# Fused self-attention block and pooled multi-head attention: an opening with fewer fill columns, the last image's end in two halves, another order on every engine

## What was changed

The parts are these.

1. WARM is (512, 128) instead of (512, 512, 256), and the fill of 256 columns behind weights_1 is gone.
2. Image 0's f and g are read by ACT in two copies; images 1, 2 and 3 by DVE in one addition each (before: ACT read image 2).
3. weights_2 is w3 alone; the two products of one column are weights_c, in a bank and with a semaphore of their own.
4. Image 3 ends in two halves of 128 pixels: each half of attend_1 has its own semaphore, the half s = 1 comes first; transposition, reciprocal, division, copy, conv_1, result and store are done for each half. The half 0 is copied by DVE and stored by SP, the half 1 is copied and stored by ACT.
5. Image 1's result goes over ACT and POOL (copy_res, add_residual), and DVE norms it; image 2's copy is on ACT, and ACT stores image 2.
6. Images 0 and 3 are pooled over POOL's rows; the mean of image 0 is made on DVE.
7. The banks of nearly all products and the lists of all engines are others; SP's too.

```diff
-WARM = (512, 512, 256)
+WARM = (512, 128)
...
-WOW_BANK, W3_BANK = 7, 7
-FG_BY = ("dve", "dve", "act", "dve")
+WOW_BANK, W3_BANK, C_BANK = 4, 7, 5
+HALVED = (3,)
+FG_BY = ("act", "dve", "dve", "dve")
...
-POOL_ON = ("dve", "dve", "dve", "dve")
+POOL_ON = ("pool", "dve", "dve", "pool")
...
             def weights_2():
-                mm(bk[:, W3_BANK, w3_at], p_("wh_t", slice(0, DH)), wow[0:DH, :], start=True, stop=True)
-                mm(bk[:, W3_BANK, c_at], p_("wc1"), p_("bo"), start=True, stop=False)
-                mm(bk[:, W3_BANK, c_at], wow[0:DH, :], p_("bh", slice(0, DH)), start=False, stop=True).then_inc(w3_ps, 1)
+                mm(bk[:, W3_BANK, w3_at], p_("wh_t", slice(0, DH)), wow[0:DH, :], start=True, stop=True).then_inc(w3_ps, 1)
+
+            def weights_c():
+                mm(bk[:, C_BANK, c_at], p_("wc1"), p_("bo"), start=True, stop=False)
+                mm(bk[:, C_BANK, c_at], wow[0:DH, :], p_("bh", slice(0, DH)), start=False, stop=True).then_inc(c_ps, 1)
...
             weights_1()
-            fill(256)
-            pe.wait_ge(fg_dve, 1)
+            pe.wait_ge(g_act, 1)
             scores_0(0)
             pe.wait_ge(wow_kept, 1)
             weights_2()
+            weights_c()
...
+            def turn_o_half(b, s):
+                rows = o_rows[:, b].rearrange("n (s i) e d -> n s (i e d)", s=S2)
+                turn(bk[:, OC_HALF_BANK[s][b], 0:P], rows[:, s], ident).then_inc(oc_half_ps[s], 1)
+
+            def conv_1_half(b, s):
+                mm(bk[:, RES_HALF_BANK[s][b], 0:P], l_("wo1"), o_cols[:, b, s * P:(s + 1) * P], start=True,
+                   stop=True).then_inc(res_half_ps[s], 1)
...
+            def turn_o_half(b, s):
+                bank = (O_BANK, O2_BANK)[s][b]
+                v.transpose(o_px[:, b, :, s * I:(s + 1) * I].rearrange("n e k r -> n e (k r)"),
+                            bk[:, bank:bank + E, s * P:(s + 1) * P]).then_inc(o_half_turned[s], 1)
...
+            def result_half(b, s):
+                v.scalar_tensor_tensor(out=res[:, b, s * P:(s + 1) * P].rearrange("c (h w) -> c h w", w=W),
+                                       in0=bk[:, RES_HALF_BANK[s][b], 0:P].rearrange("c (h w) -> c h w", w=W), scalar=l_("bo1"),
+                                       in1=y[:, b, s * PH:(s + 1) * PH, 0:W], op0=ALU.add, op1=ALU.add).then_inc(res_half_made[s], 1)
...
 # POOL
             gp.tensor_tensor(rstd[:], var_eps[:], neg_half[:], ALU.pow).then_inc(rstd_ready, 1)
+            pool.wait_ge(prep_in, 16)
+            weights_sum()
+            pool.wait_ge(c_kept, 1)
+            batch_norm()
+            pool.wait_ge(rsum0_ready[0], 1)
+            norm_0(0, 0)
             pool.wait_ge(rsum0_ready[1], 1)
             norm_0(0, 1)
-            weights_sum()
-            batch_norm()
-            norm_0(0, 0)
...
 # SP
             store_v(0)
+            load_v(0)
             sp.wait_ge(v_biased, 2)
             store_v(1)
-            load_v(0)
-            load_v(1)
             sp.wait_ge(v_biased, 3)
             store_v(2)
+            load_v(1)
             load_v(2)
```

More of the change, by code:

```diff
@@ L423, in attend_1 @@
             def attend_1(b, s):
+                bank = O2_BANK[b] if b in HALVED and s == 1 else O_BANK[b]
                 for j in range(J):
@@ L478, in _ @@
             pe.wait_ge(v0_kept["dve"], 1)
-            conv_x(0)
+            values_0(1)
             pe.wait_ge(exp0_done[1], 2)
             scores_0(2)
-            pe.wait_ge(p0_normed[0]["pool"], 1)
+            pe.wait_ge(pt0_kept[0]["dve"], 1)
+            values_0(2)
+            pe.wait_ge(pt0_kept[1]["act"], 1)
+            conv_p(0)
+            pe.wait_ge(p0_normed[0]["pool"], 2)
+            turn_0(1, 0)
             pe.wait_ge(v0_kept["dve"], 2)
-            turn_0(0, 0)
-            pe.wait_ge(pt0_kept[1]["act"], 1)
@@ L530, in _ @@
-            pe.wait_ge(v0_kept["act"], 2)
-            conv_x(3)
-            pe.wait_ge(xp_summed, 3)
-            project_v(2)
[L534 to L538, removed]
+            pe.wait_ge(late_in, 16)
+            pe.wait_ge(y_kept, 1)
+            queries(0)
+            pe.wait_ge(p0_normed[1]["dve"], 1)
+            pe.wait_ge(pt0_kept[1]["act"], 2)
+            turn_0(2, 1)
@@ new lines, in _ @@
+            conv_p(1)
+            pe.wait_ge(pt0_kept[1]["dve"], 1)
+            values_0(3)
+            turn_0(2, 0)
+            pe.wait_ge(q_copied, 1)
+            conv_x(2)
+            pe.wait_ge(xp_made["dve"], 1)
+            pe.wait_ge(y_kept, 2)
+            project_k(0)
+            pe.wait_ge(p0_normed[0]["dve"], 2)
+            turn_0(3, 0)
+            pe.wait_ge(p0_normed[1]["dve"], 2)
+            turn_0(3, 1)
+            pe.wait_ge(v0_kept["act"], 1)
+            project_v(0)
@@ new lines, in _ @@
+            pe.wait_ge(pt0_kept[0]["act"], 2)
+            conv_p(2)
+            queries(1)
+            pe.wait_ge(q_biased, 1)
+            pe.wait_ge(pt0_kept[0]["act"], 3)
+            pe.wait_ge(keys_made, 1)
+            scores_1(0)
+            pe.wait_ge(y_kept, 3)
+            conv_x(3)
+            pe.wait_ge(xp_made["pool"], 1)
+            pe.wait_ge(q_copied, 2)
+            project_k(1)
+            conv_p(3)
+            pe.wait_ge(max1_ready, 1)
+            pe.wait_ge(xp_made["pool"], 2)
@@ L719, in _ @@
             copy_res(0)
-            act.wait_ge(oc_ps, 4)
-            keep_oc(3)
-            act.wait_ge(res_made["dve"], 3)
-            store(3)
+            act.wait_ge(oc_ps, 3)
+            keep_oc(2)
+            act.wait_ge(res_ps, 2)
+            copy_res(1)
+            act.wait_ge(oc_half_ps[1], 1)
+            keep_oc_half(3, 1)
+            act.wait_ge(res_made["dve"], 1)
+            store(2)
+            act.wait_ge(res_half_made[1], 1)
+            store_half(3, 1)
         @block.vector
@@ L850, in _ @@
             max_0(2)
[L851 to L852 removed]
+            dve.wait_ge(v0_ps, 3)
+            keep_v0(2)
             dve.wait_ge(exp0_done[0], 3)
             rsum_0(2, 0)
[L855 to L856 removed]
             dve.wait_ge(exp0_done[1], 3)
@@ L923, in _ @@
             rsum_1(2)
-            dve.wait_ge(o_ps, 4)
-            turn_o(3)
-            dve.wait_ge(o_turned, 4)
-            rsum_1(3)
-            dve.wait_ge(rsum1_ready, 4)
-            norm_1(3)
-            dve.wait_ge(oc_ps, 3)
-            keep_oc(2)
-            dve.wait_ge(res_ps, 2)
-            result(1)
+            dve.wait_ge(o_half_ps[1], 1)
+            turn_o_half(3, 1)
+            dve.wait_ge(o_half_ps[0], 1)
+            turn_o_half(3, 0)
+            dve.wait_ge(o_half_turned[1], 1)
+            rsum_1_half(3, 1)
+            dve.wait_ge(o_half_turned[0], 1)
+            rsum_1_half(3, 0)
+            dve.wait_ge(rsum1_half_ready[1], 1)
+            norm_1_half(3, 1)
+            dve.wait_ge(rsum1_half_ready[0], 1)
+            norm_1_half(3, 0)
+            dve.wait_ge(oc_half_ps[0], 1)
+            keep_oc_half(3, 0)
             dve.wait_ge(res_ps, 3)
             result(2)
-            dve.wait_ge(res_ps, 4)
-            result(3)
+            dve.wait_ge(res_half_ps[0], 1)
+            result_half(3, 0)
+            dve.wait_ge(res_half_ps[1], 1)
+            result_half(3, 1)
 def windows(start, high):
```

296 lines of the change are left out of this document (151 added, 145 removed).

## The computation

```
# block 1: attention over all 256 pixels of an image (key width 16), 1x1 convolution, batch norm, relu
f, g, hv = xf @ wf + bf, xf @ wg + bg, xf @ wh + bh
beta = softmax(g @ f.T)                           # 256 x 256 for each image
att = gamma * ((beta @ hv) @ wo + bo) + xf
y = relu(batch_norm(concat([att, xf]) @ wc + bc))
# block 2: 8 heads of width 16; keys and values from a 3x3, stride 2 average pool (64 positions)
q, xp = y @ w_q + b_q, avg_pool_3x3_s2_same(y)
k, v = xp @ w_k + b_k, xp @ w_v + b_v
attn = softmax(q @ k.T / sqrt(16))                # 256 x 64 for each head and image
out = (attn @ v) @ w_o + b_o + y
```

## The kernel as it stood

| | us |
|---|---|
| median of 3 runs | 45.62 |
| lowest and highest | 45.35, 46.13 |
| the profiled execution's own time | 45.82 |
| its span, first to last instruction | 43.7 |
| PE busy in the span | 38.4 |
| DVE, ACT, POOL busy | 26.4, 18.4, 14.1 |

### Profiler output for the unedited kernel

How to read it: one execution, slowest core, us unless ns; L and a number is a source line. 1 busy time by engine, 2 the same in 40 slices (tenths; PEclk the granted TensorE clock), 3 DMA queues, 4 the chain that set the end, 5 groups by cost and what they waited for, 6 DMA issues and landing times.

```text
span 43.7 us, 1525 instructions
## 1 busy us (share of the span) xinstructions
PE 38.4 (88%) x655; PEld 27.8 (64%) x655; DVE 26.4 (61%) x63; ACT 18.4 (42%) x50; POOL 14.1 (32%) x33
## 2 busy tenths in 40 slices
PE   3999999999999999999999998997798969699300
PEld 3433547988877585979848786785676945478000
DVE  0000054489747799698799779869299204986700
ACT  3900000771949979303800543832703496543000
POOL 5945000029890006991050055031000730416000
PEclk9999999999999999999999999999999999999999
DMA  0299862000000000012403350223031000000391
GB/s 0 43 342 317 233 269 96 0 0 15 0 0 0 0 0 0 0 30 42 63 0 83 98 120 15 58 69 60 0 97 39 0 0 0 15 0 0 130 305 45
DMA packets 4054, 2.82 MB, mean 65 GB/s; under 512 B 2384, under 2 KB 3664, under 8 KB 4048
## 3 DMA queue, kind: packets, MB, share of 16 engines
q1 hardware_dynamic: 3904, 2.60, 20.8%
q10 hardware_dynamic: 144, 0.13, 0.9%
HBM read 1.94 MB, written 0.79 MB: 62 GB/s over the span
## 4 chain that ended last, share of the span: by engine, by line
PE 79%; ACT 7%; DVE 6%; issue 2%
PE bk L448 11%; PE bk L356 8%; PE bk L427 6%; PE bk L347 5%; PE bk L364 5%; ACT pt L640 5%; PE bk L395 5%; PE bk L336 5%; PE bk L351 4%; PE bk L342 4%; PE bk L379 3%; PE bk L412 3%; DVE res L818 3%; PE bk L419 3%; DVE nmax L797 3%; PE bk L320 3%
## 5 line engine op out<-in xcount | busy, mean ns | idle before, releaser
L623 ACT ACTIVATE p<-bk,nmax 128x256 f32<-128x256 f32 x8 | 3.7, 469 | 6.7 <-DVE nmax L746 6.7
L797 DVE TENSOR_REDUCE nmax<-bk 128x16 f32<-128x1024 f32 x4 | 4.9, 1225 | 1.6 <-PE bk L395 1.6
L640 ACT ACTIVATE pt<-bk 128x512 f32<-128x512 f32 x8 | 4.4, 602 | 3.3 <-PE bk L419 3.3
L448 PE MATMUL bk<-const-float32-0.0 128*128 128x512 f32 (+1 forms) x8 | 5.0, 776 | 0.8 <-PEq L1002 0.8
L251 POOL TENSOR_TENSOR xp<-xp_sum,late 128x128 f32<-128x128 f32 x4 | 2.6, 640 | 8.8 <-DVE xp_sum L767 8.8
L231 POOL TENSOR_TENSOR p0n<-p,rsum 128x256 f32<-128x256 f32 x6 | 3.6, 614 | 5.6 <-DVE rsum L750 5.6
L730 DVE TENSOR_TENSOR fg<-bk,first 128x256 f32<-128x256 f32 x3 | 1.3, 421 | 5.9 <-PE bk L322 5.9
L356 PE MATMUL bk<-pt,val 128*128 128x256 f32 x16 | 4.2, 386 | 0.0
L804 DVE STREAM_TRANSPOSE o_px<-bk 128x512 f32<-128x512 f32 x4 | 2.7, 690 | 2.5 <-PE bk L427 2.5
L448 PEld LDWEIGHTS bk<-const-float32-0.0 128*128 128x128 f32 x8 | 2.1, 293 | 3.0 <-issue 3.0
L257 POOL TENSOR_TENSOR o_rows<-o_px,rsum 128x256 f32<-128x256 f32 x3 | 1.8, 621 | 6.8 <-DVE rsum L807 6.8
(11 more groups left out here) (87 smaller groups left out, 73.6 us busy)
## 6 DMA issues: line engine op xcount, KB each, us to landing
late<-in_late SPq DMA_DIRECT2D x1, 548.0 KB, 5.3
vals<-v_d SPq DMA_DIRECT2D x8, 64.0 KB, 2.2
out_t<-res SPq DMA_DIRECT2D x3, 128.0 KB, 1.9
prep<-in_prep SPq DMA_DIRECT2D x1, 291.5 KB, 2.8
x_rest<-in_x_rest SPq DMA_DIRECT2D x1, 256.0 KB, 3.5
v_d<-v_rows SPq DMA_DIRECT2D x4, 64.0 KB, 2.4
first<-in_first SPq DMA_DIRECT2D x1, 161.5 KB, 2.3
x_rest<-in_x_rest SPq DMA_DIRECT2D x1, 128.0 KB, 3.2
```

The source lines that it names most:

```text
L448: mm(bk[:, FILL_BANK, 0:cols], zeros[:, 0:P], zeros[:, 0:cols], start=True, stop=True)
L623: sc.activation(p0[:, b, t, :].rearrange("n (m k) -> n m k", m=2), bk[:, k:k + 2, 0:P], ACT.Exp, bias=nmax0[:, b, t:t + 1], scale=1.0, acc ...
L640: sc.activation(pt1[:, b, s], group(ST_BANK[b])[:, :, s * P:(s + 1) * P], ACT.Exp, scale=1.0 / TEMP).then_inc(exp1_done[s], 1)
L797: v.tensor_reduce(nmax1[:, b, :, 0:S2 * E], group(S1_BANK[b])[:, :, 0:S2 * P].rearrange("n j (k m) -> n j k m", m=M), AX.X, ALU.max, negat ...
```

## Measured

Faster: a run takes 3.3% less time than it did.

The changed kernel takes 44.05 us, the median of four executions (43.96, 44.04, 44.06 and 47.64); the kernel before took 45.6 beside it. The ratio is 0.967, with a 95% interval of 0.962 to 0.972: faster.

What follows compares the result with a forecast made beforehand. PE was taken as the bound, 79% of the span, its queue held back 1.94 us by the opening fills. Opening -1.69, middle +0.1 and tail -0.15 sum to -1.74, giving 44.0 us, range 43.1 to 45.4.

Steps and rivals of the forecast that it cites:

- The opening: PE from the start to the scores of image 1: shorter fills bring those scores 1.69 us earlier, bounds 1.94 and 1.3.
- The constant's own call: The constant's products stay where they were on PE; w3's earlier release counts for nothing while DVE is at the maximum.
- The cover: POOL's norm_0 behind the batch norm: done near 8.2, wanted by PE near 8.6; cover 0.4, without it up to 0.4 lost.
- The middle: From the scores of image 1 to the last attention: +0.1 us, bounds -0.4 and +0.6.
- The rival of a new wait that takes half back: Middle: late pooled means of images 0 and 3, 0.6 each, and norm_0 0.3; 45.3 us at worst; chance 0.11.
- The tail: Image 3's halves +0.15, results in line -0.20, half copies and products -0.10: -0.15 us, bounds -0.45 and +0.45.
- the sum lets the clock rise where it did, near 5 us: Opening: PE's clock was assumed to go from the 1.2 GHz level to 2.4 near 5 us, as before.
- whose clock stays low past 10.5 us: Rival from the opening on: PE at half rate from 4.92, some 3.0 us lost at 11 us, 47.0 us; chance 0.05.
- My case for it: Between the scores of image 0 and its first norm, PE depends on three other engines.
- The gap ahead of the scores: PE has nothing to do between weights_1, done near 4.5, and the scores of image 0 at 4.92.
- the nearer rival: Opening: the clock rises only near 8 us, PE at half rate from 4.92; +1.3, 45.3 us; chance 0.14.
- My case against it: The same dependence on three other engines stood behind the fills before, at full rate.

Runs made afterwards that it cites:

- e2: The kernel before with only the fills cut to 640 columns, none behind weights_1: 43.91 to 44.52 us, median 44.0, ratio 0.966.
- e7: The kernel before with the 640-column fills and image 0's f and g by two ACT copies: 43.73 to 44.16 us four times, 47.27 and 47.49.
- e8: The changed kernel with one semaphore for w3 and the constant again: 43.92, 44.01, 44.24 us and four of 47.17 to 47.63.
- e9: The changed kernel with opening fills of 896 columns instead of 640: 44.63 to 44.88 us, median 44.78, ratio 0.981.
- e4: The changed kernel with the end of image 3 in one piece again: 43.77 and 43.82 us, four executions of 46.09 to 47.4.
- e1: The changed kernel repeated as it is, against the kernel before: 43.71, 43.76, 43.85, 46.16, 46.18, 46.27 us; ratio 0.958.
- e6: The changed kernel with a fill of 128 columns behind weights_1, where PE waits for ACT: 43.89, 44.08, 44.13 us and three of 47.89 to 48.01.

## Looking back

### Why the prediction was right, and where it was not

**The opening: right, 1.81 for 1.69.** The fills were to end at 2.90 and the projection to start at 3.10; it starts at 3.16. The reader was to start at 4.24 with the projection wholly at half rate; it starts at 4.12, as the second half of it already ran at 0.45. So the scores came at 4.79 (4.92 predicted) and 7.71 (7.83). The two ACT copies cost what I counted, 0.67 from 4.12 to the scores (0.68 predicted). That the scores of e2 come at 4.78 with one addition doesn't make the copies free, since the clock rose later there and the reader started later:

```profile
4.30 0.42 DVE L729 TENSOR_TENSOR fg<-bk,first 128x256 f32<-128x256 f32 x1 [4.30 <-PE bk L322]
```

In the five early profiles with 640 columns the scores of image 1 come at 7.69 (e2) to 8.21 (e7), so that the 1.81 lies at the good end of what the clock leaves. That weights_1's load is hidden held here (4.13), not in e8, where it cost 0.37 of waiting.

**The constant's own call: right, worth nothing that shows (e8).** POOL's two divisions of image 0, behind the batch norm:

```profile
7.41 1.19 POOL L244 TENSOR_TENSOR p0n<-p,rsum 128x256 f32<-128x256 f32 x2
```

The cover held. The first of the two divisions ends near 8.0, where my working had 8.2, and PE transposes it at 8.69; the second ends at 8.60, and PE comes to it near 8.9. PE shows no wait.

**The middle: -0.10 for +0.10, inside its bounds.** The reduction over 3 columns, for which no row stood, was guessed at 0.35 and took 0.35 and 0.32; the way of image 0's pooled sums was 1.60, from 12.32 + 0.56 (ACT's pixels) to 14.13 + 0.35, where I had 1.35. It was covered: the product that reads the means starts at 16.34, and the chain there is PE's alone. The way of image 3 does show in the chain (the five DVE pieces from 22.11), but by 0.05 at most, as the scores that the maximum reads end at 22.86 + 0.73 = 23.59; and the maximum starts 23.64 - 7.71 = 15.93 behind the scores of image 1, before 25.75 - 9.52 = 16.23. The rival of a new wait that takes half back did not come.

**The tail: +0.1 for -0.15; here a step failed.** DVE's end, for the earlier trace rows:

```profile
35.63 0.71 DVE L860 STREAM_TRANSPOSE o_px<-bk 128x256 f32<-128x256 f32 x2
...
36.49 0.47 DVE L869 TENSOR_TENSOR o_rows<-o_px,rsum 128x128 f32<-128x128 f32 x2
...
38.10 0.48 DVE L882 SCALAR_TENSOR_TENSOR res<-bk,late,y 128x256 f32<-128x256 f32 x1 [0.33 <-PE bk L467]
38.50 0.60 DVE L877 SCALAR_TENSOR_TENSOR res<-bk,late,y 128x128 f32<-128x128 f32 x2
```

DVE did better than I said: 35.63 to 36.96 is 1.33 (1.54 predicted, 1.39 before), and the results in line take 1.00 (1.15 predicted, 1.35 before). From the chain's last exponentials to the last result it is 39.10 - 33.80 = 5.30, before 41.26 - 35.71 = 5.55. But from the last result to the end of the span it is 2.8, before 2.4. The stores, on SP's queue and on ACT's:

```profile
37.70 1.62 SPq L216 DMA_DIRECT2D out_t<-res  x2
39.36 0.45 SPq L213 DMA_DIRECT2D out_t<-res  x1
```

```profile
38.62 0.40 ACTq L684 DMA_DIRECT2D out_t<-res  x1
39.13 0.37 ACTq L681 DMA_DIRECT2D out_t<-res  x1
```

The sentence that failed is "The two last stores are issued one behind the other on ACT, the last at its result; I leave its time to landing as it was". On ACT it came so: image 2 at 38.62, half 1 at 39.13, 0.03 behind its result. But the half 0 goes over SP, which is at the store of image 1 until 39.32, so that the half whose result is made first, at 38.50 + 0.34 = 38.84, is stored last, at 39.36.

This order alone does not explain the later end, as the other profiles show. Of e9, SP's queue and ACT's, then DVE's last results:

```profile
39.99 0.43 SPq L213 DMA_DIRECT2D out_t<-res  x1
```

```profile
40.00 0.37 ACTq L681 DMA_DIRECT2D out_t<-res  x1
```

```profile
39.37 0.60 DVE L877 SCALAR_TENSOR_TENSOR res<-bk,late,y 128x128 f32<-128x128 f32 x2
```

Here the last store is ACT's, 0.03 behind the last result at 39.97, as predicted, and the span (42.7) still ends 2.8 behind that result. What differs is the time from issue to landing, which the prediction left as it was. The last row of each kernel's stores, before and then e9:

```profile
out_t<-res ACTq DMA_DIRECT2D x1, 128.0 KB, 2.0
```

```profile
out_t<-res ACTq DMA_DIRECT2D x1, 64.0 KB, 2.3
```

In all eight profiles with halves the span ends 2.65 to 2.77 behind the last result, in three of them with SP's half stored last and in five with ACT's; in the five profiles of the old order it is 2.40 to 2.42, and with image 3 whole (e4) 2.27. So behind the last result the halves cost 0.2 to 0.5, whichever store is the last. Why a store of half the bytes lands later is open; other queues or other distances between the stores were not tried.

**The sum and the clock.** -1.81 - 0.10 + 0.1 = -1.8, against -1.74; 44.05 against 44.0. That these agree so closely is in part luck: the opening and the middle came 0.12 and 0.20 better than forecast and the tail 0.25 worse. The upper end of my range also took 0.15 for a tail whose own bound was 0.45; with that it would have been some 45.7 instead of 45.4. The step "the sum lets the clock rise where it did, near 5 us" was right for 29 of 53 executions with this opening. That the median of the result fell among these is luck too: one of its four executions was late, but three of six in e1, whose median is 45.0, and four of six in e4, whose median is 46.1.

In the late ones the rival came in whose clock stays low past 10.5 us: in the four profiles taken of them it rises between 10.5 (e4, 46.12 us) and 13.4 (e6, 47.89 us). Its price was about right: I had 47.0, its executions took 46.1 to 48.6, and between the two profiles of the changed kernel it is 47.64 - 43.76 = 3.88, all of it there by the chain's last exponentials (36.59 + 1.09 - 33.80 = 3.88). Its chance was not: 0.05, where 24 of 53 have it. My case for it, that PE depends on three other engines there, is not what shows: in the late profile PE's timeline has no gap from 4.99 on. The gap ahead of the scores, which I had put to the nearer rival, is no reason either (e6); the products of one column were never taken out, so that they are not tested. My case against it, that the same work ran at full rate before, could not bear on it, since that work stood behind a clock that the longer fills had already raised.

What the runs show is that late executions go with short fills: 24 of 53 at 640 columns, one of 18 at 768 and 896, none of 66 at 1280. What makes one execution of a program early and the next late stays open.

The Trainium skill, "TensorE: Matmul & The Clock Gate", section "Part 1: The HAM clock gate (the "warmup" mystery)", has the transition shift by about half a microsecond from run to run. The runs agree that it shifts and differ on how far: with the same fills the products change their length from 0.66 to 0.45 behind 3.59 in one profile, and in another the scores still take 0.81 at 10.20 and 0.50 only at 13.98.

### What to carry to other kernels

Fills at the head of a program can be cut down to what the first load takes, but what they are cut to is to be judged by many executions: here 640 columns gained some 1.5 to 2 us in about half of them and lost up to 2.5 in the others, while 896 gained 1.2 to 1.3 at the median and stayed below the fastest execution of before each time. Read the clock from the length of one kind of product along the program, not from the granted clock alone. And where work at the end is cut in halves, follow it to the landing of the last store: here the last result came 0.25 sooner behind the exponentials, and the end of the span some 0.3 later behind the result.

### What the runs showed that I had not expected

- With no gap in PE's timeline from 4.99 on (in e6 from 0.76 on), the products stayed at half rate until near 13, in a kernel that in other executions, with the same instructions, reached full rate by 4.13.
- The granted clock was printed as 1.00 for a stretch in which 49 products took 2.50 us, and for one in which they took 1.30.
- Closing PE's only gap in the opening with a fill did not keep the clock from coming late: 3 of 6 with it, and 3 of 6 without it in e1.
- The halves' last store took 2.1 to 2.3 us to land with 64 KB, where the whole one of before took 2.0 with 128 KB.
